# A two-layer transformer kernel: gates and row statistics moved into the first layer's last turn, and new positions for the steps that share one bank

**Profiler page.** The page is one execution under the profiler, slowest core; times in us unless marked ns, Lnnn a source line. Parts: engine busy times, 40 slices in busy tenths (PEclk is TensorE's granted clock), DMA queues, the critical chain, the costliest instruction groups (busy, mean ns, idle before and its releaser), DMA issues. The chain is left out here.

```text
span 1159.8 us, 20895 instructions
## 1 busy us (share of the span) xinstructions
PE 988.6 (85%) x7882; PEld 670.0 (58%) x7882; DVE 772.8 (67%) x2108; ACT 472.4 (41%) x829; POOL 48.4 (4%) x60
## 2 busy tenths in 40 slices
PE   2668898989898999648989898998989886899996
PEld 0434555555555556314757666665657575788886
DVE  6776777777777777386657574748797754465643
ACT  1126464746464666425425243333335211223231
POOL 7100000000000000010000000000000000000000
PEclk9889898999898999869999999988999866899996
DMA  4462312222121300000000000000000000000000
GB/s 126 103 106 65 50 45 42 51 38 57 30 66 22 74 14 3 2 2 3 1 1 1 1 1 1 1 4 1 1 1 2 1 1 1 1 19 10 19 10 18
DMA packets 34934, 28.86 MB, mean 25 GB/s; under 512 B 5265, under 2 KB 33649, under 8 KB 34833
## 3 DMA queue, kind: packets, MB, share of 16 engines
q1 hardware_dynamic: 34832, 27.52, 11.3%
HBM read 18.10 MB, written 8.45 MB: 23 GB/s over the span
## 5 line engine op out<-in xcount | busy, mean ns | idle before, releaser
L614 DVE TENSOR_REDUCE l_mx<-ps 128x1 f32<-128x512 f32 (+3 forms) x352 | 214.4, 636 | 79.8 <-PE ps L438 76.9
L530 ACT ACTIVATE l_PT<-ps 128x512 f32<-128x512 f32 x320 | 181.9, 597 | 130.3 <-PE ps L458 128.0
L434 PE MATMUL ps<-l_kS,l_qS 128*128 128x256 bf16 (+3 forms) x512 | 131.3, 308 | 9.3 <-DVE l_mx L614 6.3
L454 PE MATMUL ps<-l_qS,l_kS 128*128 128x384 bf16 (+3 forms) x512 | 123.4, 304 | 10.4 <-DMA l_qS<-l_mT 10.4
L472 PE MATMUL ps<-l_PT,l_va 128*32 128x512 f32 (+3 forms) x1024 | 92.4, 457 | 1.3 <-ACT l_PT L530 1.3
L438 PE MATMUL ps<-maskb,identb 128*128 128x128 bf16 (+2 forms) x352 | 87.1, 248 | 0.0
L434 PEld LDWEIGHTS ps<-l_kS,l_qS 128*128 128x128 bf16 x512 | 45.0, 99 | 71.9 <-DVE l_mx L614 31.8
L458 PE MATMUL ps<-maskb,identb 128*128 128x256 bf16 (+1 forms) x320 | 81.5, 255 | 0.0
L1161 PEld LDWEIGHTS ps<-l_lv,l_PT 128*128 128x128 f32 x512 | 65.7, 205 | 20.3 <-issue 14.9
L1161 PE MATMUL ps<-l_lv,l_PT 128*128 128x65 f32 x512 | 67.1, 288 | 5.5 <-issue 3.5
L454 PEld LDWEIGHTS ps<-l_qS,l_kS 128*128 128x128 bf16 x512 | 46.1, 100 | 37.8 <-DMA l_qS<-l_mT 11.6
(11 more groups left out here) (290 smaller groups left out, 1873.1 us busy)
## 6 DMA issues: line engine op xcount, KB each, us to landing
by_feature<-l_part SPq DMA_DIRECT2D x16, 384.0 KB, 2.4
l_qS<-by_feature SPq DMA_DIRECT2D x96, 64.0 KB
l_kS<-by_feature SPq DMA_DIRECT2D x96, 64.0 KB
out_dram<-xs SPq DMA_DIRECT2D x8, 256.0 KB, 2.4
xs<-in_L_attn_x_dram SPq DMA_DIRECT2D x2, 256.0 KB, 2.7
l_PT<-in_L_ffn_wkv_heavy_dram SPq DMA_DIRECT2D x1, 512.0 KB, 4.7
l_qS<-l_mT SPq DMA_DIRECT2D x32, 12.0 KB
w<-in_L_ffn_W_dram SPq DMA_DIRECT2D x2, 256.0 KB, 10.7
```

What stands on the lines that cost most here:

```text
L434: pe.matmul(ps[:, bank, x * N:(x + 1) * N], lhsT=q[:, h, qt * P:(qt + 1) * P], rhs=k[:, h, 0:N], start=x == 0, stop=False)
L454: pe.matmul(ps[:, bank, c:c + N], lhsT=kS[a][:, h, kt * P:(kt + 1) * P], rhs=qS[a][:, h, kt * P:S], start=c == 0, stop=False)
L530: act.activation(PT[:, n % PT_SLOTS, :], ps[:, BANK_S + (b * N_EXP + n) % SLOTS, :], ACT.Exp).then_inc(exped, 1)
L614: dve.tensor_reduce(mx[:, grp % 2, qt, heads[0]:heads[-1] + 1], ps[:, BANKS_MAX[(b * N_MAX + n) % 3], 0:len(heads) * (qt + 1) * P].rearran ...
```

**Starting point.**

| what | value |
|---|---|
| time, median of 3 executions | 1154.06 us (1151.01 to 1163.77) |
| the profiled execution's own time / its span | 1161.59 us / 1159.8 us |
| TensorE busy (matmul) | 988.6 us, 85% |
| VectorE busy | 772.8 us, 67% |
| ScalarE busy | 472.4 us, 41% |
| row maxima on VectorE (L614) | 352 of 636 ns mean, 214.4 us; 79.8 us idle before them |
| exponentials on ScalarE (L530) | 320 of 597 ns mean, 181.9 us |
| last addition of the first layer (L638) | starts at 486.79 us, takes 0.69 us |

**Reference program.**

```python
x = L0_attn_x                                  # [8, 512, 128]
# each layer: x <- x + attention(_layernorm(x)) + feed_forward(_layernorm(x))
def _L0_attn_ref(x, w_qkv, b_qkv, w_out, b_out):    # 16 heads of 8
    q, k, v = jnp.split(x @ w_qkv.T + b_qkv, 3, axis=-1)
    ...
    scores = jnp.einsum('bhqd,bhkd->bhqk', q, k) / np.sqrt(hd)
    scores = scores + _alibi_causal_mask(S, scores.dtype)
    probs = jax.nn.softmax(scores, axis=-1)
    out = jnp.einsum('bhqk,bhkd->bhqd', probs, v)
    ...
    return out @ w_out.T + b_out

def _L0_ffn_ref(x, Ws1, Ws2, W1, W2, Wr):
    out_shared = _sq_relu(xf @ Ws1) @ Ws2
    logits = xf @ Wr
    top_vals, top_idx = jax.lax.top_k(logits, TOP_K)     # 2 of 8
    rw = jax.nn.softmax(top_vals.astype(jnp.float32), axis=-1).astype(x.dtype)
    ...
    prob = jnp.trunc(prob)
    h = _sq_relu(jnp.einsum('td,edf->tef', xf, W1))
    y = jnp.einsum('tef,efd->ted', h, W2)
    out_routed = jnp.einsum('ted,te->td', y, prob)
    return (out_shared + out_routed).reshape(shape)
# the second layer: an attention over Chebyshev features, then local and routed attention
...
```

**Modification.** The positions of the steps in bank 7 are set anew (norm, turn, project, logits, hidden, lay_out, v, out_turn, out_project), and the maxima run 18.5 positions ahead of their scores instead of 24. The work of `gates` becomes steps of the last turn, as do `bn_stats` of the first seven batches and their `bn_aggr` and inverse root; `layer1` does these only for the eighth batch, after it has normed the other seven. If an expert is wanted, `routed_experts` makes the statistics again. The function `gates` and its call go. At the start GpSimd makes the masks before it clears the value tiles, which now wait for the first normed batch.

```diff
+EARLY = (B - 1) * T
+
+
+def row_scales(dve, link, g, tiles):
+
+    for n in range(tiles.start, tiles.stop):
+        ins = dve.bn_aggr(g.row_stats[:, n, :], g.row_parts[:, n, :])
+    link(ins)
+    link(dve.tensor_scalar(g.row_var[:, tiles], g.row_stats[:, tiles, 1], EPS, None, ALU.add))
+    for half in range(2):
+        inv_sqrt(dve, link, g.row_var[:, tiles], g.row_rstd[:, tiles], g.row_tmp[:, tiles], half)
 
...
 TURN = 48
 SCORES_FROM, SCORE_STEP = -0.2, 1.2
-MAX_FROM, MAX_STEP = -24, TURN / N_MAX
-PROJECT_AT = (17.8 - 2 * TURN, 24 - 2 * TURN)
+MAX_FROM, MAX_STEP = -18.5, TURN / N_MAX
+PROJECT_AT = (33.8 - 2 * TURN, 45.8 - 2 * TURN)
 
 
 def l0_batch():
 
-    yield from ((u - 2 * TURN, "norm", n) for n, u in enumerate((0.5, 2.5, 3.5, 4.6)))
-    yield 11.7 - 2 * TURN, "turn"
+    yield from ((u - 2 * TURN, "norm", n) for n, u in enumerate((12.5, 14.5, 16.5, 17.6)))
+    yield 25.3 - 2 * TURN, "turn"
     for n, u in enumerate(PROJECT_AT):
         yield u, "project", n
         yield u + 1.54, "split", n, 0
         yield u + 5, "split", n, 1
-    yield 31 - 2 * TURN, "lay_out", 0
-    yield 48.2 - 2 * TURN, "lay_out", 1
-    yield 32 - 2 * TURN, "logits"
-    yield 35 - 2 * TURN, "hidden"
-    yield 5.3 - TURN, "v"
+    yield 36.3 - 2 * TURN, "logits"
+    yield 0.3 - TURN, "hidden"
+    yield 8.5 - TURN, "lay_out", 0
+    yield 20.5 - TURN, "lay_out", 1
+    yield 21.8 - TURN, "v"
     for k in range(N_MAX):
         yield MAX_FROM + k * MAX_STEP, "max", k
     for grp in range(GROUPS):
             yield SCORES_FROM + (u + 2.01) * SCORE_STEP, "weigh", quad_of(u)
     for grp in range(GROUPS):
         yield SCORES_FROM + (N_GRP * (grp + 1) + 3.3) * SCORE_STEP, "turn_out", grp
-    yield 55, "out_turn"
-    yield 57.7, "out_project"
+    yield 9.8 + TURN, "out_turn"
+    yield 12.2 + TURN, "out_project"
 
 
 def l0_steps():
 
     steps = [(MAX_FROM - 1, 0, "later_weights"), (0.5, 0, "later_loads")]
+    end = TURN * (B - 1)
+    steps += [(end + 15 + 2.5 * k, k, "row_parts") for k in range(B - 1)]
+    steps += [(end + 33, B - 1, "gates"), (end + 35, B - 1, "row_scales")]
     steps += [(TURN * b + u, b, *step) for b in range(B) for u, *step in l0_batch()]
     return [(name, b, idx) for _, b, name, *idx in sorted(steps, key=lambda step: step[0])]
...
+        top = m.sb("top8", [P, B * T, 8])
+        d = m.sb("gate_d", [P, 4, B * T])
+        total = m.sb("gate_total", [P, 1])
+        topped, gate_exped, counted, summed, flagged, parts_made = (m.sem(n) for n in "topped gate_exped counted summed flagged parts_made".split())
...
+            pool.wait_ge(xn_made, upto(0, 1, 1))
             for a in range(2):
                 pool.memset(va[a][:, :, :, HD0:32], 0.0).then_inc(v_set, 1)
             pool.memset(mpart_full[:].bitcast(F32), 0.0).then_inc(m_clear, 1)
...
+                elif name == "gates":
+                    pe.wait_ge(counted, 1)
+                    pe.wait_ge(maxed, upto(B, N_MAX, 0))
+                    pe.matmul(ps[:, BANKS_MAX[0], 0:1], lhsT=g.ones[:], rhs=total[:], start=True, stop=True).then_inc(summed, 1)
...
+                elif name == "gates":
+                    act.wait_ge(topped, 1)
+                    act.activation(d[:, 1, :], d[:, 0, :], ACT.Exp).then_inc(gate_exped, 1)
...
+                elif name == "row_parts":
+                    dve.wait_ge(x_made, upto(b, 1, 1))
+                    for t in range(T):
+                        ins = dve.bn_stats(g.row_parts[:, b * T + t, :], g.xs[:, b * T + t, :])
+                    ins.then_inc(parts_made, 1)
+                elif name == "gates":
+                    N = B * T
+                    dve.wait_ge(l_made, upto(B, 1, 0))
+                    for t in range(N):
+                        ins = dve.max(top[:, t, :], g.logits[:, t, :])
+                    link(ins)
+                    dve.tensor_tensor(d[:, 0, :], top[:, :, 1], top[:, :, 0], ALU.subtract).then_inc(topped, 1)
+                    dve.wait_ge(gate_exped, 1)
+                    link(dve.tensor_scalar(d[:, 2, :], d[:, 1, :], 1.0, None, ALU.add))
+                    link(dve.reciprocal(d[:, 3, :], d[:, 2, :]))
+                    link(dve.tensor_scalar(d[:, 3, :], d[:, 3, :], 1.0, None, ALU.is_ge))
+                    link(dve.tensor_tensor(g.gate[:], g.logits[:], top[:, :, 0:1].to_broadcast([P, N, 8]), ALU.is_equal))
+                    link(dve.tensor_tensor(g.gate[:], g.gate[:],
+                                           d[:, 3, :].rearrange("p (n a) -> p n a", a=1).to_broadcast([P, N, 8]), ALU.mult))
+                    dve.tensor_reduce(total[:], g.gate[:], AX.XY, ALU.add).then_inc(counted, 1)
+                elif name == "row_scales":
+                    dve.wait_ge(parts_made, B - 1)
+                    row_scales(dve, link, g, slice(0, EARLY))
+                    dve.wait_ge(summed, 1)
+                    dve.tensor_copy(g.any_gate[:], ps[:, BANKS_MAX[0], 0:1]).then_inc(flagged, 1)
...
-def gates(nc, g):
...
+            sp.wait_ge(g.late_loaded, 16 * LATE_LOADS)
...
+            pool.sem_clear(g.spent_sems)
...
                 dve.wait_ge(added, B + 1)
+                link = Chain(dve, dch)
+                for n in range(EARLY):
+                    ins = dve.bn_stats(g.row_parts[:, n, :], g.xs[:, n, :])
+                link(ins)
+                row_scales(dve, link, g, slice(0, EARLY))
...
             first = Chain(dve, scaled)
-            for n in range(B * T):
-                ins = dve.bn_stats(st_all[:, n, :], g.xs[:, n, :])
-            first(ins)
-            for n in range(B * T):
-                ins = dve.bn_aggr(mv_all[:, n, :], st_all[:, n, :])
-            first(ins)
-            first(dve.tensor_scalar(var, mv_all[:, :, 1], EPS, None, ALU.add))
-            for half in range(2):
-                inv_sqrt(dve, first, var, rstd, tmp, half)
             for b in range(B):
+                if b == B - 1:
+                    for n in range(EARLY, B * T):
+                        ins = dve.bn_stats(g.row_parts[:, n, :], g.xs[:, n, :])
+                    first(ins)
+                    row_scales(dve, first, g, slice(EARLY, B * T))
                 for t in range(T):
                     n = b * T + t
...
-        gates(nc, g)
```

More of the change, by code:

```diff
@@ L318, in _ @@
             pool.memset(kS[0][:].bitcast(F32), 0.0).then_inc(rows_clear, 1)
[L319 to L328, removed]
             pool.affine_select(out=g.maskb[:, 0, :], in_=g.maskb[:, 0, :], compare_op=ALU.is_ge, fill=NEG, base=0,
@@ L344, in _ @@
             pool.tensor_copy(g.identb[:], g.ident[:]).then_inc(ident_b, 1)
+            pool.wait_ge(xn_made, upto(0, 1, 1))
+            for a in range(2):
+                pool.memset(va[a][:, :, :, HD0:32], 0.0).then_inc(v_set, 1)
+            pool.memset(mpart_full[:].bitcast(F32), 0.0).then_inc(m_clear, 1)
+            pool.memset(g.ws1[:, 64:P], 0.0).then_inc(padded, 1)
+            pool.wait_ge(padded, 1)
+            pool.memset(g.ws2[64:P, :], 0.0).then_inc(padded, 1)
+            pool.wait_ge(padded, 2)
+            pool.wait_ge(v_set, 2)
+            for a in range(2):
+                pool.memset(va[a][:, :, :, HD0:HD0 + 1], 1.0).then_inc(v_set, 1)
             for rows in (kS[1], qS[1]):
@@ L641, in _ @@
             dve.wait_ge(mb, 15)
-def gates(nc, g):
[L652 to L677, removed]
-            dve.wait_ge(flagged, 1)
[L680 to L696, removed]
+            dve.wait_ge(flagged, 1)
 def routed_experts(nc, g):
@@ L708, in routed_experts @@
         r2 = m.sb("r2", [P, 4, S])
-        (e_set, gate_copied, g_turned, gT_made, h_made, spread, relu_made, squared, gated, y_made, added) = (
+        (e_set, gate_copied, g_turned, gT_made, h_made, spread, relu_made, squared, gated, y_made, added, dch) = (
             m.sem(n) for n in (
-                "e_set gate_copied g_turned gT_made h_made spread relu_made squared gated y_made added").split())
+                "e_set gate_copied g_turned gT_made h_made spread relu_made squared gated y_made added dch").split())
         block = ctx.enter_context(nc.Block())
@@ L929, in layer1 @@
         rmax = m.sb("rmax", [1, ROUTES])
-        st_all = ob[:, 0, 0:B * T * 6].rearrange("p (n x) -> p n x", x=6)
-        mv_all = ob[:, 1, 0:B * T * 2].rearrange("p (n x) -> p n x", x=2)
-        var, rstd, norm, fine, tmp = (ob[:, 2, k * B * T:(k + 1) * B * T] for k in range(5))
+        mv_all, rstd, tmp = g.row_stats, g.row_rstd[:], g.row_tmp[:]
+        norm, fine = (ob[:, 2, k * B * T:(k + 1) * B * T] for k in range(2))
         xn_all = [tk[:, 1 + b, :, :] for b in range(B)]
@@ L1801, in __init__ @@
         self.any_gate = m.sb("any_gate", [P, 1], I32)
+        self.row_parts = m.sb("row_parts", [P, B * T, 6])
+        self.row_stats = m.sb("row_stats", [P, B * T, 2])
+        self.row_var, self.row_rstd, self.row_tmp = (m.sb(f"row_{n}", [P, B * T]) for n in ("var", "rstd", "tmp"))
         self.xnT_all = m.sb("kept_x", [P, B * T * (D + 1)])
```

**Outcome.** Faster: a run takes 3.1% less time than it did.

| what | time | against before |
|---|---|---|
| before, median of 4 | 1155.36 us (1151.01 to 1163.77) | |
| with the change, median of 4 | 1116.72 us (1115.43 to 1119.85) | 38.6 us less, ratio 0.9685, 95% interval 0.9651 to 0.9719 |

Lines have moved: the maxima are now L666, their parts L675 and their turn on TensorE L467, the output scaling L682, the value product L422, the last addition of a batch L690, the normed rows of the second layer L1300.

What follows compares the result with a forecast made beforehand. The prediction took TensorE to set the pace in the first layer's steady part, stopping once a turn. Savings of 20 + 13 + 3 = 36 us from 1154 us gave 1118 us, range 1098 to 1138 us.

Steps and rivals of the forecast that it cites:

- TensorE's stop in each turn: First layer's steady turns: TensorE's wait before the value product costs some 5.4 us a turn; 20 us of near 35 comes back.
- The rival in which the norm costs 4 us more a turn: Norm among scaling and maxima makes TensorE wait 4 us more in seven first-layer turns: 1169 us; chance 0.04 (slower over 1%).
- The earlier start: Start of the first layer: maxima lead by 5.5 positions less, bringing first scores forward by about five maxima, 3 us.
- The moved work falls in the last turn, where VectorE has room: First layer's last turn: maxima end early there, so VectorE has room for the moved work; no cost entered in the sum.
- The boundary: Between first and second layer: removing the gates' block saves 6 us, moving statistics and inverse roots 7 us, 13 in all.

**Why the prediction was right in its total, and where its steps failed.**

The change makes the kernel 38.6 us faster (1155.36 to 1116.72 us); forecast were 36 us, to 1118 us. The main cause is the new positions of the first layer's steps: alone they take 30.3 us off. They shorten TensorE's waits for VectorE (in four full turns it was idle for 14.2 us with the change, 23.9 before) and bring the first scores forward. The rest of the change alone takes 12.3 us off. That the sum of the forecast, 20 + 13 + 3, came so close is in part two misses that cancel.

- **TensorE's stop in each turn, 20 us forecast: held in the full turns.** The prediction said that TensorE stops once a turn for some 3.4 us because norm, output scaling, parts of the maxima and maxima meet on VectorE, that the slow clock behind it costs another 2 us, and that half to two thirds would come back, since the norm meets the same steps at its new place. The stop became 2.5 us at most instead of 3.9, with the granted clock at 0.50 in one window of 2 us behind it. Full turns went from 54.8 us to 51.2, 3.6 us each; over six turns with a norm that is an estimate of 22 us. With the value product alone moved away from the scaling, turns took 52.1 us, and in three of four the clock stayed at 1.00; the one in which it fell was 1.2 us longer, where the prediction had put 2 us on the slow clock. With the norm alone put back into the changed kernel they took 52.2 us. So the distance between the scaling and the next step in the bank and the norm's place both count, and in a full turn distance counts more (2.7 of 3.6 us). The rival in which the norm costs 4 us more a turn did not come.
- **The earlier start, 3 us forecast: mis-sized.** The prediction counted only five maxima fewer before the first scores. With the new positions alone TensorE's first weight load for the scores came at 63.3 us instead of 73.2, 9.9 us earlier, and its waits for DMA between 20 and 145 us fell from 10.0 to 5.8 us. The first batch ended 17.4 us earlier, and the first layer 32.4 us earlier, of which the four full turns make up 16.1. Some of the 17.4 us is work that moved behind the end of the first batch, the fourth batch's norm above all: with only the norm put back into the changed kernel the first batch ended 10.7 us later, and the last three turns took 5.2 us less. What each of the other moved steps brings was not tried.
- **"The moved work falls in the last turn, where VectorE has room": this step failed.** VectorE had room, but TensorE takes its steps in order, and the sum of the gates stood in the midst of its scores. TensorE waited 4.9 us for the total, then worked at a granted clock of 0.50. The last turn grew from 34.1 to 42.3 us with the moved work alone. With only this sum put behind the last scores it took 34.7 us, and the kernel 1111.11 us, 5.6 us less than with the change as it is.
- **The boundary, 13 us forecast: 10.8 us measured.** This is the time from the last addition of the first layer to the first product norm of the second, 33.6 us before and 22.8 with the change. The gates' block and the statistics of seven batches went as forecast. But VectorE's products that norm the rows, 0.26 us each before (8.29 us for 32), took 0.36 (10.19 us for 28), because GpSimd's fills, which before ran beside the statistics, now ran beside the products. With the fills held back until seven batches were normed the 28 products took 7.27 us. It did not pay, as ScalarE then waited for the fills, and the kernel took 1120.80 us.
- **GpSimd's new order at the start: not in the sum at all.** The prediction did not speak of it. With the positions left alone and only the rest of the change in, the first batch ended 7.7 us earlier (143.5 to 135.8), and GpSimd's order is all that differs up to there. Before, two fills of 3.5 us by GpSimd held VectorE's first normed rows, four products in 7.30 us; with the fills behind them the products took 1.12 us.

The start on GpSimd (7.7 us gained) and the longer last turn (8.2 us lost, of which the place of the gates' sum is 5.6 us of the kernel's time) had both been left out, and hid each other. It was the separate runs that showed them, not the total.

On the fills the Trainium skill, "SBUF — State Buffer", section "Who interferes with whom", says that VectorE and GpSimd share a pair of ports, that a `tensor_scalar` can hold or want it in its two-port mode, and that the one that comes second waits for the whole instruction. This trace agrees: 7.30 us against 1.12 us for four products, with two fills of 3.5 us beside them. The same section has an instruction with one input outside that mode free of it, and here the 32 `bn_stats` before the change took 6.28 us with the fills beside most of them, 0.20 us each, no more than the 0.86 us of four without.

**What to carry to other kernels.**

Work that moves into a pipeline must be placed for every engine that touches it: room on the engine that does the work is not enough if another one, in order, has to wait for its result; put the consumer where the result is long there. Steps that share one bank should stand apart from a reader that is queued behind other work: here several short waits, 18.9 us idle in four turns with the clock down in one of them, cost less than one long wait a turn, 23.9 us idle with the clock down in all four. When fills are moved or uncovered, look at what the vector engine does beside them and at who needs them.

**What the runs showed of the hardware.**

- VectorE's products from on-chip memory to on-chip memory (128x128, float32) waited for GpSimd's fills: 7.30 us for four instead of 1.12, 10.19 us for 28 instead of 7.27. Even operations on 128x4 elements were held, 1.61 and 1.76 us instead of 0.17.
- TensorE's granted clock went to 0.50 after stops of 3.9, 3.5 and also 2.5 us. With a stop of 1.6 us and short ones beside it, it stayed at 1.00 in three of four full turns (51.8 us each) and went to 0.50 in the fourth (53.0 us). At 0.50 it is the lower of its two levels, 1.2 GHz.
